# Widening a first pass and its mode mixes to 128 contracted partitions with zero rows

## The diff under test

The first pass and the mixes take all 128 partitions as the contracted dimension. The table `wz` gets 128 rows instead of 19, the added ones zero, and the partitions of `form_in` above the 19 are cleared by GpSimd and VectorE, half of each buffer by each, ahead of the first loads, which now wait for that. The mix weights `wt` get 128 rows, of which VectorE clears the upper 64 once before the loads fill rows 0 to 79; the rows of `act` that face the zero weights hold what the layer's own passes left in them. The sums are unchanged.

```diff
@@ -176,7 +176,7 @@
         w = inp[f"L{n}_conv_weight"].reshape(C, C, 9).transpose(1, 0, 2)
         c[f"sph{n}_w"], c[f"sph{n}_b"] = np.ascontiguousarray(np.tile(w, (16, 1, 1))), col(inp[f"L{n}_conv_bias"], 13)
 
-    m, m0 = z(CS, LAYERS, CS), z(KX, 96)
+    m, m0 = z(CS, LAYERS, CS), z(128, 96)
     for g in range(G):
         for t in range(S2):
             o = (g * S2 + t) * WID
@@ -1059,14 +1059,16 @@
         both, minus = ph.sb("both", [4 * NX, 20 * SB]), ph.sb("minus", [4 * NX, 20 * SB])
         coef = ph.sb("coef", [4 * NX, CH // 2, 2 * SB])
         fw, fh = ph.sb("fw", [128, 2 * SB]), ph.sb("fh", [128, 2, 4 * NX])
-        wz = ph.sb("wz", [KX, 96])
+        wz = ph.sb("wz", [128, 96])
         om1 = ph.sb("om", [CH, XC * 4 * B * KY])
-        wt = ph.sb("wt", [2 * CH, WTS, XC * KY, CH])
+        wt = ph.sb("wt", [128, WTS, XC * KY, CH])
         work = ph.sb("work", [128, 6, 3 * LAYERS])
         wbias = ph.sb("wbias", [CH, LAYERS])
         pz = ph.ps("pz", [128, 4, NB])
         pj, pw = ph.ps("pj", [128, 2, NB]), ph.ps("pw", [128, 2, NB])
 
+        wt_blank = ph.sem("wt_blank")
+        blank, blank_half = ph.sem("blank"), ph.sem("blank_half")
         tables, iw_in, set_up, beta_in, step, scaled, filled = (ph.sem(n) for n in ("tables", "iw_in", "set_up", "beta_in", "step", "scaled", "filled"))
         (z_done, a_out, turned, w_done, c_out, h_done, d_out, m_out, both_out, coef_in, j_done, j_out) = (ph.sem(n) for n in (
             "z_done", "a_out", "turned", "w_done", "c_out", "h_done", "d_out", "m_out", "both_out", "coef_in", "j_done", "j_out"))
@@ -1077,7 +1079,7 @@
 
         def xm(b):
             n = XC * 2 * B * KY
-            return act_b[0:2 * CH, :, :, :].rearrange("p n c h -> p (n c h)")[:, b * n:(b + 1) * n].rearrange("p (x r f) -> p x r f", x=XC, r=2)
+            return act_b[:, :, :, :].rearrange("p n c h -> p (n c h)")[:, b * n:(b + 1) * n].rearrange("p (x r f) -> p x r f", x=XC, r=2)
 
         def om(b):
             n = XC * 4 * B * KY
@@ -1100,11 +1102,15 @@
                                      xn2[:, :, u * 4 * W + t * PIX:u * 4 * W + t * PIX + PIX].rearrange("h c f -> c h f")).then_inc(unit_in[u % 2], 16)
 
                 sp.dma_start(wz[:, :], k["fc0"]).then_inc(tables, 16)
+                sp.wait_ge(blank, 1)
+                sp.wait_ge(blank_half, 1)
                 load_x(0)
                 sp.dma_start(form_in[2 * C:KX, 0, :], k["coords"]).then_inc(tables, 16)
                 sp.dma_start(fw[:, :], k["fw"]).then_inc(tables, 16)
                 sp.dma_start(work[:, 0, :], k["betas"]).then_inc(beta_in, 16)
                 sp.dma_start(wbias[:, :], k["w_bias"]).then_inc(beta_in, 16)
+                sp.wait_ge(blank, 2)
+                sp.wait_ge(blank_half, 2)
                 load_x(1)
                 sp.dma_start(form_in[2 * C:KX, 1, :], k["coords"]).then_inc(tables, 16)
                 sp.dma_start(fh[:, :, :], k["fh"]).then_inc(tables, 16)
@@ -1121,7 +1127,7 @@
                     layer, n = m // CHUNKS, m % CHUNKS
                     if m >= WTS:
                         sp.wait_ge(mix_done, (m - WTS + 1) * TILES)
-                    sp.dma_start(wt[:, m % WTS, :, :], k["mix_w"][layer, n]).then_inc(wt_in[m % WTS], 16)
+                    sp.dma_start(wt[0:2 * CH, m % WTS, :, :], k["mix_w"][layer, n]).then_inc(wt_in[m % WTS], 16)
 
                 def load_modes(m):
                     for half in range(2):
@@ -1135,6 +1141,7 @@
                     for ri in range(2):
                         sp.dma_start(mixed[ri, XC * (m % CHUNKS):XC * (m % CHUNKS) + XC].rearrange("x c f -> c x f"), om(m % 2)[:, :, ri, :]).then_inc(stored[m % 2], 16)
 
+                sp.wait_ge(wt_blank, 1)
                 for layer in range(LAYERS):
                     if layer:
                         sp.wait_ge(j_done, (8 * layer - 8) * NJ + NJ)
@@ -1200,6 +1207,9 @@
 
             @block.gpsimd
             def _(pool):
+                for b in range(2):
+                    nc.gpsimd.memset(form_in[:, b, H * PIX // 2:H * PIX], 0.0).then_inc(blank, 1)
+                    pool.wait_ge(blank, b + 1)
                 for n in range(LAYERS * UNITS):
                     if n:
                         pool.wait_ge(both_out, 64 * n)
@@ -1209,6 +1219,8 @@
             @block.tensor
             def _(pe):
                 pe.wait_ge(set_up, 2)
+                pe.wait_ge(blank, 2)
+                pe.wait_ge(blank_half, 2)
                 pe.wait_ge(tables, 16 * 7)
 
                 def pointwise(layer, u, t):
@@ -1226,7 +1238,7 @@
                         pe.wait_ge(a_out, n * NZ + t - 3)
                     for m in range(4):
                         h = 4 * t + m
-                        left = chan[:, h % 32 * PIX:(h % 32 + 1) * PIX] if layer else form_in[0:KX, u % 2, h * PIX:(h + 1) * PIX]
+                        left = chan[:, h % 32 * PIX:(h % 32 + 1) * PIX] if layer else form_in[:, u % 2, h * PIX:(h + 1) * PIX]
                         mm = nc.tensor.matmul(pz[:, t % 4, m * 96:(m + 1) * 96], left, cols[:, h * CS:h * CS + 96] if layer else wz[:, :],
                                               start=m == 0, stop=True, skip_group_check=True)
                     mm.then_inc(z_done, 1)
@@ -1346,6 +1358,9 @@
 
             @block.vector
             def _(dve):
+                nc.vector.memset(wt[64:128, :, :, :], 0.0).then_inc(wt_blank, 1)
+                for b in range(2):
+                    nc.vector.memset(form_in[:, b, 0:H * PIX // 2], 0.0).then_inc(blank_half, 1)
                 nc.vector.memset(wsm[:, :, :], 0.0).then_inc(set_up, 1)
                 nc.vector.memset(cols[:, COLS:COLS + 16], 0.0).then_inc(set_up, 1)
                 dve.wait_ge(beta_in, 32)
```

## What the kernel has to compute

```python
h = concatenate([xg, gridb], axis=2)          # 2 channels a group, 2 coordinates
h = _gconv1x1(h, fc0_w, fc0_b)                # first pass: the channel product
for i in range(4):
    xf = rfft2(h)                             # rows and columns by DFT matrices
    lo = einsum('bgixy,gioxy->bgoxy', xf[..., :12, :12], w1c)      # mode mixes
    hi = einsum('bgixy,gioxy->bgoxy', xf[..., 64-12:, :12], w2c)
    h = irfft2(out_ft) + _gconv1x1(h, w_w[i], w_b[i])
    if i < 3:
        h = _gswish(h, betas[i])
h = _gswish(_gconv1x1(h, fc1_w, fc1_b), betas[3])
return _gconv1x1(h, fc2_w, fc2_b)
```

## The kernel as it stood

| | |
|---|---|
| median of 3 runs | 3541.56 us (3535.78 to 3544.45) |
| the profiled execution's own time | 3535.98 us |
| its span | 3534.2 us |
| mean granted TensorE clock | 0.87 of full speed |
| TensorE busy | 2931.7 us (83%) |
| VectorE / ScalarE / GpSimd busy | 1844.6 / 1394.4 / 697.7 us |
| layer 0, first product to last row product | about 1193 to 1500 us of the span |
| its mixes | 1530 to 1593 us |
| before layer 0, TensorE waits for the tables and the input | 52.2 us, until 1193.16 |
| VectorE memset, 24x4224 float32 | 3578 ns |
| GpSimd memset, 128x8192 float32 | 6961 ns |
| granted clock as layer 1 begins with 96-row products (1608.5 us) | 0.50 to 1615, 0.94 to 1618, then 1.00 |
| first load of `wz` issued | 1157.37 us |

### Profiler output for the unedited kernel

How to read it: one execution, slowest core, us unless ns; L and a number is a source line. 1 busy time by engine, 2 the same in 40 slices (tenths; PEclk the granted TensorE clock), 3 DMA queues, 4 the chain that set the end, 5 groups by cost and what they waited for, 6 DMA issues and landing times. The chain is left out here.

```text
span 3534.2 us, 44282 instructions
## 1 busy us (share of the span) xinstructions
PE 2931.7 (83%) x16948; PEld 2234.9 (63%) x16948; DVE 1844.6 (52%) x2409; ACT 1394.4 (39%) x2331; POOL 697.7 (20%) x651
## 2 busy tenths in 40 slices
PE   0799997969484499968997899978997799999758
PEld 0344441136253499867996899967996788787535
DVE  6888773335536111144553545444553478888643
ACT  1877773422122111143332433343332466565422
POOL 3888400013110000000000000000000044444410
PEclk9999998989797576758998699958998599999879
DMA  8200014579334544666776587766776724332123
GB/s 209 56 23 0 23 37 140 156 156 201 97 93 134 106 94 95 156 205 149 192 168 176 160 204 161 179 192 149 193 167 177 165 49 77 65 63 51 59 89 92
DMA packets 343979, 437.88 MB, mean 124 GB/s; under 512 B 260410, under 2 KB 302010, under 8 KB 317394
## 3 DMA queue, kind: packets, MB, share of 16 engines
q1 hardware_dynamic: 343304, 430.36, 50.4%
q0 software_dynamic: 496, 5.01, 0.4%
HBM read 258.55 MB, written 168.58 MB: 121 GB/s over the span
## 5 line engine op out<-in xcount | busy, mean ns | idle before, releaser
L1026 DVE STREAM_TRANSPOSE spec_chan<-spec_form_in 128x1024 f32<-128x1024 f32 x256 | 492.2, 1946 | 65.8 <-PE fno_pz L1230 65.7
L1316 ACT ACTIVATE fno_act<-fno_pz 128x320 f32<-128x320 f32 x512 | 223.8, 437 | 700.6 <-PE fno_pz L1230 700.5
L1397 DVE COPY fno_wfreq<-fno_pw 128x240 f32<-128x240 f32 x256 | 97.7, 395 | 596.8 <-PE fno_pw L1258 594.8
L1207 POOL TENSOR_SCALAR fno_minus<-fno_both 96x960 f32<-96x960 f32 x32 | 83.4, 2605 | 1549.4 <-DVE fno_both L1405 1549.4
L1230 PEld LDWEIGHTS fno_pz<-spec_cols,spec_chan 128*128 128x128 f32 x3072 | 348.2, 192 | 12.3 <-issue 9.5
L1230 PE MATMUL fno_pz<-spec_cols,spec_chan 128*128 128x96 f32 x3072 | 350.0, 275 | 2.0 <-ACT spec_cols L1324 2.0
L1281 PE MATMUL fno_pz<-fno_act,fno_wt 80*40 80x64 f32 x2304 | 248.7, 308 | 108.2 <-DMA fno_act<-scratch_modes 101.3
L1258 PE MATMUL fno_pw<-fno_fw,fno_act 128*128 128x96 f32 x2560 | 323.5, 288 | 14.5 <-DVE fno_wfreq L1397 8.7
L1258 PEld LDWEIGHTS fno_pw<-fno_fw,fno_act 128*128 128x128 f32 x2560 | 311.4, 203 | 27.7 <-DVE fno_wfreq L1397 15.6
L1281 PEld LDWEIGHTS fno_pz<-fno_act,fno_wt 80*40 80x40 f32 x2304 | 245.6, 184 | 113.6 <-issue 113.5
L1531 POOL TENSOR_TENSOR head_hact_lo<-head_hact,head_hact_hi 128x512 fp32r<-128x512 f32 x128 | 227.8, 1783 | 403.5 <-DVE head_hact_hi L1678 403.5
(11 more groups left out here) (155 smaller groups left out, 4614.8 us busy)
## 6 DMA issues: line engine op xcount, KB each, us to landing
scratch_form<-fno_act SPq DMA_DIRECT2D x32, 2560.0 KB, 17.0
spec_form_in<-scratch_form SPq DMA_DIRECT2D x64, 1024.0 KB
fno_act<-scratch_modes SPq DMA_DIRECT2D x128, 180.0 KB
nca_win<-scratch_xnp SPq DMA_DIRECT2D x66, 329.7 KB
fno_coef<-scratch_mixed SPq DMA_DIRECT2D x48, 360.0 KB, 10.8
spec_form_in<-scratch_form SPq DMA_DIRECT2D x32, 512.0 KB
fno_wt<-table_mix_w SPq DMA_DIRECT2D x32, 450.0 KB, 10.3
gn_x<-scratch_x SPq DMA_DIRECT2D x12, 1024.0 KB
```

The costliest lines, as they stand in the source:

```text
L1026: return nc.vector.transpose(chan[:, to * TR * PIX:(to + 1) * TR * PIX].rearrange("p (h q w) -> p h q w", h=TR, q=4), src)
L1316: nc.scalar.activation(act_b[:, n % 2, :, 4 * t:4 * t + 4], z, ACT.Silu if layer else ACT.Copy).then_inc(a_out, 1)
```

## Forecast, written ahead of the run

The prediction took TensorE's granted clock to bound the kernel where the change acts. Its terms, 66 + 16 - 2 + 44 - 9 - 4, gave 111 us less, 3430 us, with a range of 3400 to 3485 us.

## Measured

Run time went down by 2.4%.

The changed kernel takes 3449.47 us as a median of 4 runs (3448.12 to 3453.49), against 3538.74 us of the kernel before: a ratio of 0.9758, 95% interval 0.9739 to 0.9777, some 89 us less. The span of the profiled execution fell from 3534.2 to 3448.4 us, and the mean granted clock rose from 0.87 to 0.92.

The account below looks back on a forecast made before the run.

Parts of the forecast that it names:

- The direction and the cause of the gain: First pass and mixes: both widened products, zeros included, get the full clock; chance 0.91 of faster by over 0.3%.
- First pass and column products: First pass from 182.6 to 117 us, 66 less; layer 0's column products from 93.4 to 77 us, 16 less.
- the first cold microseconds: Taken off the savings of the first pass and column products: 2 us.
- The delay at the start: Before the first loads: VectorE's memsets, 4.9 us and twice 3.5 us, send them out some 9 us later.
- denser transfers behind layer 0: Behind layer 0's last units: transfers closer together cost perhaps 4 us more.
- The mixes: Four layers of mixes: from 62 to about 51 us each, 11 us less a layer, 44 us in all.
- the floor: In the mixes: VectorE and ScalarE, busy with evictions, keep a layer from going below near 43 us.
- The sum: Whole kernel: 66 + 16 - 2 + 44 - 9 - 4 = 111 us less, 3430 us.

## Review

### Why the prediction came out right, and what it mis-sized

**The direction and the cause of the gain: right.** The prediction took it that the 19-row first pass runs at half clock because of its few contracted rows, and that rows of zeros would bring the full clock. The kernel fell from 3538.74 to 3449.47 us (ratio 0.9758, 0.9739 to 0.9777). With the first pass alone put back to 19 rows, all clearing and waits kept, the kernel took 3534.60 us, 0.9998 of the one before: without the wide first pass nothing of the gain is left, as the 10.1 us that the wide mixes save in that run's trace go into a wait for the tables that is 10.3 us longer. In that run the granted clock was 0.50 with TensorE busy 6.00 of 6.00 us on 19-row products, and it fell back to 0.50 within the next unit's first pass; with 128 rows, 109 of them zero, it was 1.00 after some 6 us and stayed there to the end of layer 0's products. These are the two levels of the granted clock, 1.2 and 2.4 GHz.

The Trainium skill's page "TensorE: Matmul & The Clock Gate", section "LDWEIGHTS (loading the stationary operand)", says that a weight load's time goes by its columns and not by its contracted rows. The trace agrees: at a clock of 0.50 the first pass's loads of 128 columns took 328 ns in the mean with 19 rows and 333 ns with 128. Its matmuls followed each other, by the median from start to start, at 213 ns at 0.50 and at 112 ns at 1.00, with 19 rows before as with 128 after. So the added rows themselves cost next to nothing on TensorE; what they changed is the clock.

**First pass and column products: right.** Forecast were 66 us less, with 2 us taken off for the first cold microseconds, and 16 us less; the traces show 62.9 (182.6 to 119.7) and 20.1 (323.5 to 303.4, of which layer 0's own went from 93.4 to 73.4). The column products did not change, but they follow a first pass that no longer leaves the clock at 0.50.

**The delay at the start: right.** Forecast were 9 us, for the clearing that the first loads wait for; TensorE's wait for the tables grew from 52.2 to 61.4 us. The forecast 4 us for denser transfers behind layer 0 came out as 5.1 (the wait ahead of its mixes, 29.5 to 34.6 us).

**The mixes: the term that was mis-sized.** Forecast were 44 us less, 11 a layer: evictions with about 43 us of busy time a layer were taken as the floor, and the mixes were to shrink from 62 to 51 us. TensorE's busy time did just that (248.7 to 204.5 us, 51 a layer), but the stretches from the first mix to the next layer's first products fell only from 316.1 to 308.1 us, 8 us in four layers. With the mixes put back to 80 rows the kernel's medians were 3463.5 and 3465.5 us, 14 to 16 us more, known to about 11 us either way. The step that failed is the one from busy time to time: the sum has no term for what TensorE would wait for once it was faster. Within the mixes it now stood idle for 42.4 us, where it was 6.9 before. Of these, 32.8 us are waits for the loads of a chunk's modes: each ends 0.09 us after the last of them landed. The rest are waits for evictions. The evictors have two output buffers, which the prediction never looked at, and waited 111 us (both engines together) for the stores that free them, where it was 47.5 us. No engine's own work fills the some 62 us that a layer's mixes still took: without a break and at full clock TensorE did 144 matmuls in 11.68 us, which is 47 us for a layer's 576, and the evictors were busy for 39.6 and 42.2 us a layer.

With half of those stores all but left out in three layers, the widened mixes gained 22.9 us outside the wait behind them and the 80-row mixes 5.5 us; with half of the loads all but left out instead, the stretches fell by 18.8 us. So what TensorE gave back was taken by the round of evict, store and load on one shared queue. The width is worth 2 us a layer as the kernel stands (5.8 us in layers 1 to 3) and 8 us a layer with half the stores (23.7 us).

**The sum.** By the two traces it is 62.9 + 20.1 + 8.1 less 9.2 and 5.1, that is 76.8 us of the 85.8 us by which the span fell. Some 5 us of the rest are not the change's: the first load of the Fourier layers (`wz`), ahead of which nothing was changed, left at 1152.42 us of the span instead of 1157.37; in the eight traces it left anywhere from 1148.68 to 1160.80 us. That the forecast of 3430 us was only 19 us off, with 36 us too many for the mixes, is in part luck: the column products gave 4 us more than forecast, and some 9 us by the traces belong to no term of the sum. Whether the wide mixes are worth more than the 8 us that the traces show stays open, as the medians are too wide to tell.

### What to carry to other kernels

Read the granted clock beside the busy share: an engine that is busy 100% at 0.50 has speed left (here from 213 to 112 ns a matmul in the first pass, from 107 to 80 in the mixes), and a contraction over few partitions can be the reason; zero rows cost one clearing, some 9 us here, and next to no matmul time. Then ask, before counting the gain, what comes next behind the engine that is sped up: the pace of the evictions with their hand-overs, how many output buffers there are, how long a store takes to free one, and when the next loads land that share its queue. The gain was whole where TensorE alone set the pace (the first pass) and nearly nil where it was only just the slowest of three (the mixes).

### What the runs showed of the hardware that was not expected

The clock of the wide mixes does not stay up: in the 46.40 us behind their first part it averaged 0.93, and TensorE, no longer the slowest, was busy for only 34.08 us of it. Nor was the full clock worth the same to both: by the median from start to start, the first pass's products went from 213 to 112 ns, those of the mixes from 107 to 80. Half of the mixes' loads and half of their stores turned out to be worth nearly the same time on the kernel, 3427.99 and 3425.66 us (ratios 0.9683 and 0.9695), although one stands ahead of the work and the other behind it.
